# Graph layer over a dense 8192 x 8192 adjacency: x's load moved to the block queue, a buffer split off, tile 0's chunks and the sums of gathered rows reordered

### What is the reference?

```python
def _layernorm(x, axis=-1, eps=1e-5): ...
def _lap_mul(A, x):
    d = 1.0 / jnp.sqrt(jnp.sum(A, axis=-1))
    return d[:, None] * (A @ (d[:, None] * x))

# x 8192x128, adj (A) 8192x8192 float32, sigma 1, k 4
h = jnp.maximum(_layernorm(x, axis=-1), 0.0)
z = _lap_mul(A, h) @ W1 + b1
z = jax.nn.leaky_relu(z, negative_slope=0.1)
sq = jnp.sum(z * z, axis=-1)
d2 = jnp.maximum(sq[:, None] + sq[None, :] - 2.0 * (z @ z.T), 0.0)
S = jnp.exp(-jnp.sqrt(d2 + 1e-10) / (2.0 * sigma))
S = the k largest of each row of S, 0.0 elsewhere
out = x + _lap_mul(S + A, h) @ W2 + b2
```

### What was edited?

The second load of x (parts 1 to 3) is issued by SyncE behind the first four blocks, on the queue of the blocks, with a semaphore of its own; before, ScalarE issued it in its own program. The buffer of h W2's output no longer shares its place with the buffer of the squares, and ScalarE waits for the store of the part before only when it is about to write that buffer. The last slab of z gets PSUM bank 5 for its sum, the squares use banks 6 and 7, and TensorE does the first two chunks of tile 0 before the last squares, ScalarE's work on the last squares comes behind chunk 1. In the last stage VectorE sums the gathered rows of slab s + 1 before the output of slab s, into one of two buffers, and adds the stored partial sums of slab s + 1 behind that output.

```diff
--- before.py
+++ after.py
@@ -198,7 +198,6 @@
         hs = at(r2 + 14336, "hs", [P, QT, D])
         hT = at(r2 + 16384, "hT", [P, QT * P])
         square = at(r2 + 18432, "square", [P, PREP_TILES, D])
-        hw2_out = at(r2 + 18432, "hw2_out", [P, PREP_TILES, D])
         z_lo = at(r2, "z_lo", [P, N], f32r)
         ring_more.append(at(r2, "ring_more1", [P, RING, BLOCK]))
         r3 = room(4 * N)
@@ -211,6 +210,7 @@
         outs = [at(r3 + 16384 + GAT_BYTES + 2048 * i, f"outs{i}", [P, QT, D]) for i in range(2)]
         r4 = room(4 * N)
         y_hi = at(r4, "y_hi", [P, TILES, D], f32r)
+        hw2_out = at(r4 + 8192, "hw2_out", [P, PREP_TILES, D])
         kept_high = [at(r4 + 16384 + 8192 * i, f"kept_high{i}", [P, BLOCK]) for i in range(2)]
         row1 = at(r4, "row1", [P, N])
         part_in = [at(r4 + 2 * GAT_BYTES + 2048 * i, f"part_in{i}", [P, SLAB]) for i in range(GATS)]
@@ -238,7 +238,7 @@
         w_part_lo = [at(r7 + 8192 * i, f"w_part_lo{i}", [P, PART_TILES, D], f32r) for i in range(2)]
         w_part_hi = [at(r7 + 8192 * i + 4096, f"w_part_hi{i}", [P, PART_TILES, D], f32r) for i in range(2)]
         w_late = at(r7 + 8192, "w_late", [P, 2 * PART_TILES, D])
-        near = at(r7, "near", [P, QT, D])
+        near = [at(r7 + 2048 * i, f"near{i}", [P, QT, D]) for i in range(2)]
         v_all = sb("v_all", [P, TILES, 8])
         i_all = sb("i_all", [P, TILES, 8], u32)
         kern = sb("kern", [P, TILES, TOPK])
@@ -282,6 +282,7 @@
         row0_clear = sem("row0_clear")
         small_loaded = sem("small_loaded")
         x_loaded = sem("x_loaded")
+        x_rest_loaded = sem("x_rest_loaded")
         block_loaded = [sem(f"block_loaded{i}") for i in range(LATE_RING)]
         added = sem("added")
         multiplied = sem("multiplied")
@@ -384,6 +385,10 @@
         def split2(k):
             return k, 16 * (loads_in(k % RING) + k // RING + 1), k % RING, k
 
+        def sum_bank(slab):
+
+            return slab % 4 if slab < SLABS - 1 else 5
+
         def slot3(k):
 
             return k % RING if k < EARLY_BLOCKS else (k - EARLY_BLOCKS + RING) % LATE_RING
@@ -463,6 +468,9 @@
                     if loads1[j][3] != "later":
                         wait_alone(sp, multiplied, MULT_CREDIT + mults1.index((loads1[j][0], loads1[j][2])) + 1)
                 sp.dma_start(block1(i), at_blocks[slab, q, :, :]).then_inc(block_loaded[slot1[i]], 16)
+                if i == RING - 1:
+                    sp.dma_start(xn[:, PREP_TILES:TILES, :], x_tiles[:, PREP_TILES:TILES, :]
+                                 ).then_inc(x_rest_loaded, 16)
 
             def slot_free(this):
 
@@ -640,6 +648,8 @@
                     if j < BATCHES - 1:
                         relu(b + 1)
                     wait_alone(act, hw_ps, b + 1)
+                    if part and j == 0:
+                        act.wait_ge(hw2_stored, part * 16)
                     both = bank(5, 2).rearrange("p (c w d) -> p c w d", c=QT, w=2)
                     nc.scalar.activation(hw1[:, ds(b * QT, QT), :], both[:, :, 0, :], ACT.Copy).then_inc(hw_saved, 1)
                     nc.scalar.activation(hw2_out[:, j * QT:(j + 1) * QT, :], both[:, :, 1, :],
@@ -656,6 +666,8 @@
             def y_highs(t):
 
                 if t < QT * 2 + 1:
+                    if t == PREP_SLABS + 1:
+                        act.wait_ge(hw2_stored, 16 * PREPS)
                     y_high(t - 1)
                 elif t > LOW_SLOTS_UNTIL:
                     y_high(t - 1)
@@ -682,12 +694,7 @@
                 if t:
                     root_of(t - 1)
                 if prep:
-                    if t:
-                        wait_alone(act, hw2_stored, t * 16)
                     normalise(t)
-                if t == 0:
-
-                    act.dma_start(xn[:, PREP_TILES:TILES, :], x_tiles[:, PREP_TILES:TILES, :]).then_inc(x_loaded, 16)
                 if prep:
                     prepare(t)
                 if t:
@@ -711,12 +718,12 @@
             def split_squares(slab):
 
                 wait_alone(act, sq_ps, slab + 1)
-                nc.scalar.activation(nsq_col[:, slab * QT:(slab + 1) * QT], bank(6)[:, 0:QT],
+                nc.scalar.activation(nsq_col[:, slab * QT:(slab + 1) * QT], bank(7)[:, 0:QT],
                                      ACT.Copy).then_inc(sq_col_made, 1)
                 group, g = divmod(slab, QT)
                 if g < QT - 1:
                     return
-                nc.scalar.activation(sq_hi[:, :], bank(5), ACT.Copy).then_inc(sq_hi_made, 1)
+                nc.scalar.activation(sq_hi[:, :], bank(6), ACT.Copy).then_inc(sq_hi_made, 1)
                 act.wait_ge(sq_hi_made, group + 1)
                 if group:
                     act.wait_ge(sq_lo_made, group)
@@ -733,7 +740,7 @@
             for k in range(READS2 + 4):
                 if k < READS2:
                     high_parts(split2(k))
-                if k - 3 in start2[1:]:
+                if k - 3 in start2[1:-1]:
                     split_squares(start2.index(k - 3) - 1)
                 if k == 1:
                     root_of(SLABS - 1)
@@ -806,6 +813,8 @@
                                          bank(GROUP_BANKS * (n % 2), size), ACT.Identity, scale=2.0,
                                          bias=nsq_col[:, t:t + 1]).then_inc(score_saved, 1)
                     start += size
+                    if n == 1:
+                        split_squares(SLABS - 1)
                     for part in range(EARLY_PARTS):
                         if n == RUNS[part][0] * NCHUNKS - AHEAD - 2:
                             w_high(part)
@@ -915,7 +924,7 @@
                 first, prep = slab == 0, slab < PREP_SLABS
                 def sweep1():
                     if prep:
-                        dve.wait_ge(x_loaded, 16 if first else 32)
+                        dve.wait_ge(x_loaded if first else x_rest_loaded, 16)
                         xq = xn[:, ds(slab * LT, LT), :]
                         nc.vector.tensor_reduce(mean[:, :], xq, AX.X, ALU.add).then_inc(ln_step, 1)
                         dve.wait_ge(ln_step, slab * 3 + 1)
@@ -970,7 +979,7 @@
                 if group:
                     dve.wait_ge(sq_lo_made, group)
                 dve.wait_ge(sq_hi_made, group + 1)
-                nc.vector.tensor_tensor(rest[:, :], bank(5), sq_hi[:, :], ALU.subtract).then_inc(sq_rest, 1)
+                nc.vector.tensor_tensor(rest[:, :], bank(6), sq_hi[:, :], ALU.subtract).then_inc(sq_rest, 1)
                 dve.wait_ge(sq_picked, group + 1)
                 dve.wait_ge(sq_rest, group + (1 + TURN))
                 nc.vector.scalar_tensor_tensor(parts_sq[:, :], rest[:, :], row_is[:, 2:3], parts_sq[:, :],
@@ -982,7 +991,7 @@
                                                ALU.mult, ALU.add).then_inc(sq_lo_made, 1)
 
             def z_of(slab):
-                up = bank(slab % 4)
+                up = bank(sum_bank(slab))
                 dve.wait_ge(d_row_made, slab + (1 + TURN))
                 products_done(dve, start2[slab + 1])
                 if slab:
@@ -1090,9 +1099,9 @@
                 dve.wait_ge(xs_loaded[slab % GATS], 16 * (slab // GATS + 1))
                 if slab == 0:
                     dve.wait_ge(b2_placed, GATS)
-                else:
-                    dve.wait_ge(outs_made, slab)
-                nc.vector.tensor_reduce(near[:, :, :], gat[slab % GATS][:, :, :, :].rearrange("p c k d -> p c d k"),
+                elif slab >= 2:
+                    dve.wait_ge(outs_made, slab - 1)
+                nc.vector.tensor_reduce(near[slab % 2][:, :, :], gat[slab % GATS][:, :, :, :].rearrange("p c k d -> p c d k"),
                                         AX.X, ALU.add).then_inc(near_made, 1)
 
             def output(slab):
@@ -1104,15 +1113,17 @@
                     t = slab * QT + c
                     ins = nc.vector.scalar_tensor_tensor(outs[slab % 2][:, c, :],
                                                          bank(4 + slab % 2)[:, c * P:(c + 1) * P], deg2[:, t:t + 1],
-                                                         near[:, c, :], ALU.mult, ALU.add)
+                                                         near[slab % 2][:, c, :], ALU.mult, ALU.add)
                 ins.then_inc(outs_made, 1)
 
             add_early(0)
+            sum_near(0)
             for slab in range(SLABS):
                 if slab + 1 < SLABS:
+                    sum_near(slab + 1)
+                output(slab)
+                if slab + 1 < SLABS:
                     add_early(slab + 1)
-                sum_near(slab)
-                output(slab)
 
 
         @block.tensor
@@ -1198,18 +1209,20 @@
 
                 group, g = divmod(slab, QT)
                 pe.wait_ge(zsq_made, slab + 1)
+                if slab == 0:
+                    pe.wait_ge(rowsum_saved, 1)
                 pe.wait_ge(sq_col_made, slab)
                 if g == 0:
                     pe.wait_ge(sq_rest, group + TURN)
```

(17 more changed lines are left out.)

### What does the profiler show before the change?

The page is one execution under the profiler, slowest core; times in us unless marked ns, Lnnn a source line. Parts: engine busy times, 40 slices in busy tenths (PEclk is TensorE's granted clock), DMA queues, the critical chain, the costliest instruction groups (busy, mean ns, idle before and its releaser), DMA issues. The chain is left out here.

```text
span 2924.1 us, 25916 instructions
## 1 busy us (share of the span) xinstructions
PE 2660.3 (91%) x9906; PEld 1673.9 (57%) x9906; DVE 2252.3 (77%) x1080; ACT 1291.6 (44%) x1509; POOL 1099.2 (38%) x678
## 2 busy tenths in 40 slices
PE   2266789999999998988999999999999999899997
PEld 1133334444477776655777777777777777644443
DVE  7787887888798998899888788877878789722233
ACT  1111000000067775545666666766667676512122
POOL 0000000000000010002666666777766666667774
PEclk8688889999999999999999999999999999999999
DMA  9778898999788887001445555555544545799994
GB/s 379 294 277 344 349 385 346 385 386 369 294 347 344 330 324 257 7 1 36 163 166 172 162 158 161 166 175 163 174 156 153 178 154 159 241 348 395 397 396 144
DMA packets 154155, 719.06 MB, mean 246 GB/s; under 512 B 16561, under 2 KB 55730, under 8 KB 74674
## 3 DMA queue, kind: packets, MB, share of 16 engines
q1 hardware_dynamic: 99314, 659.73, 59.5%
q0 software_dynamic: 17408, 33.57, 5.1%
q10 hardware_dynamic: 37312, 24.12, 2.7%
HBM read 683.80 MB, written 33.55 MB: 245 GB/s over the span
## 5 line engine op out<-in xcount | busy, mean ns | idle before, releaser
L580 POOL TENSOR_TENSOR ring_lo<-ring,a_hi 128x1024 fp32r<-128x1024 f32 x320 | 769.5, 2435 | 598.7 <-ACT a_hi L781 598.7
L805 ACT ACTIVATE row<-psum,nsq_col 128x1536 f32<-128x1536 f32 (+1 forms) x384 | 536.2, 1399 | 475.4 <-PE psum L1252 440.6
L1069 DVE MAX8 v_all<-row 128x8 f32<-128x8192 f32 x64 | 556.2, 8691 | 207.7 <-ACT row L805 207.7
L1074 DVE FIND_INDEX8 i_all<-v_all,row 128x8 uint32<-128x8192 f32 x64 | 555.8, 8685 | 0.0
L1245 PE MATMUL psum<-z_hi 128*128 128x512 f32 x1024 | 429.3, 419 | 25.9 <-ACT row L805 24.1
L561 POOL TENSOR_TENSOR diag<-ident,deg 128x512 f32<-128x512 f32 x16 | 30.5, 1906 | 1104.8 <-PE psum L1224 1011.5
L1246 PE MATMUL psum<-z_lo,z_hi 128*128 128x512 f32 x1024 | 405.6, 396 | 0.0
L781 ACT ACTIVATE a_hi<-ring 128x1024 fp32r<-128x1024 f32 x320 | 319.9, 1048 | 6.8 <-PE psum L1277 6.4
L934 DVE TENSOR_TENSOR acc<-acc,ring 128x2048 f32<-128x2048 f32 x114 | 261.9, 2297 | 71.2 <-DMA ring<-at_blocks 66.6
L1249 PE MATMUL psum<-z_hi,z_lo 128*128 128x512 f32 x1024 | 298.2, 393 | 0.0
L1158 PE MATMUL psum<-kept_low,hw 128*128 128x512 f32 x512 | 235.2, 608 | 63.4 <-DVE hw L910 55.9
(11 more groups left out here) (135 smaller groups left out, 3130.3 us busy)
## 6 DMA issues: line engine op xcount, KB each, us to landing
ring<-at_blocks SPq DMA_DIRECT2D x429, 1024.0 KB, 5.1
kept_low<-at_blocks SPq DMA_DIRECT2D x98, 1024.0 KB, 8.2
ring_more<-at_blocks SPq DMA_DIRECT2D x64, 1024.0 KB, 19.4
kept_high<-at_blocks SPq DMA_DIRECT2D x29, 1024.0 KB, 9.2
partials<-part_out POOLq DMA_DIRECT2D x64, 256.0 KB, 4.7
hw_table<-hw_out ACTq DMA_DIRECT2D x4, 1024.0 KB, 7.0
partials<-part_out SPq DMA_DIRECT2D x16, 256.0 KB, 5.5
gat<-x ACTq DMA_DIRECT2D x16, 256.0 KB, 30.4
```

What stands on the lines that cost most here:

```text
L580: nc.gpsimd.tensor_tensor(ring_lo[:, k % RING, here], block[:, here], high3(k, hf).bitcast(f32), ALU.subtract).then_inc(pool_lo_made, 1)
L805: nc.scalar.activation(rows[t % 2][:, start * SLAB:(start + size) * SLAB], bank(GROUP_BANKS * (n % 2), size), ACT.Identity, scale=2.0, bia ...
L1069: nc.vector.max(v_all[:, t, :], rows[t % 2][:, :]).then_inc(max_found, 1)
L1074: nc.vector.max_index(i_all[:, t, :], v_all[:, t, :], rows[t % 2][:, :]).then_inc(row_free, 1)
```

### What were the times without the change?

| what | value |
|---|---|
| median of 3 | 2933.49 us (2927.38 to 2939.66) |
| profiled execution | 2925.95 us, span 2924.1 us |
| TensorE busy | 2660.3 us (91%) |
| VectorE busy | 2252.3 us (77%) |
| ScalarE busy | 1291.6 us (44%) |
| GpSimd busy | 1099.2 us (38%) |
| sums of gathered rows, line 1095 | 16, of 5420 ns each |
| late adds of slabs 3, 4 and 5 (line 1085) begin at | 2642.30, 2663.79, 2685.29 us |
| rate of the DMA in the first 73 us | 379 GB/s |
| searches, lines 1069 and 1074 | 64 each, of 8691 and 8685 ns |

### What was expected?

VectorE's adds were taken to pace the start and TensorE the end, with VectorE pacing the tiles after the boundary. Gains of 15 + 9 - 2 = 22 us gave 2912 us, range 2899 to 2928.

### Faster or slower?

Change in run time: -0.87%.

The kernel after takes 2907.07 us (median of 5 runs, 2904.14 to 2913.85); the kernel before, in 5 runs beside it, 2933.49 us (2927.14 to 2939.66). The ratio is 0.9913, with a 95% interval of 0.9896 to 0.9930: 0.87% faster, about 25 us. The two profiled executions lie closer together, with spans of 2924.1 and 2910.6 us; the first experiment shows how much one execution scatters.

The account below looks back on a forecast made before the run.

Parts of the forecast that it names:

- the start: VectorE's adds in the first slabs: both waits removed, 15 of 18.4 us kept, the rest perhaps becoming waits for blocks.
- the end: Last stage, paced by TensorE: 13 us lost at slab 1's transposes, about 10.5 us gained behind the last product; net 2 lost.
- The wait for the squares: Start: VectorE stands 13.45 us for squares that ScalarE holds back until h W2's first store lands; the own buffer removes it.
- The wait for x: Start: VectorE stands 4.97 us for x; loading it on the new queue removes this wait.
- The boundary: Last slab of z to scores: two of six chunks run earlier, first search about 9 us earlier, and this lasts.
- both named terms: Last stage: TensorE loses 13 us at slab 1's transposes; about 10.5 us leave the chain behind the last product.
- The strongest way to the slower side: Last stage: ScalarE's waits make TensorE stand at every transpose, 30 us or more, giving 2940 us; slower had chance 0.06.

Follow-up runs that it names:

- the first experiment: Kernel before with only x's rest on the block queue and an own buffer for h W2's output: 2920.4 us, ratio 0.9956 (0.9941 to 0.9971).

### Why was the prediction right, and where two of its terms were not?

**The outcome.** The prediction was 2912 us, within 2899 to 2928; the kernel takes 2907.07 us, 0.87% less than before (0.70 to 1.04%). The main cause is the wait of VectorE for the squares of x in slab 1, which is gone: with nothing but h W2's output moved to a buffer of its own, the kernel took 2918.38 us, a ratio of 0.9955 (0.9938 to 0.9972), 13 us of the 25. The rest is the boundary to the scores (alone 0.9970, 9 us) and the last stage (alone 0.9983, 5 us). The three parts alone (start, boundary, end) add up to 0.0044 + 0.0030 + 0.0017 = 0.91%, and together give 0.87%: within their intervals they do not disturb each other. That the time came so near the forecast is in part luck: the start gave 13 us where 15 were counted, the end gained 5 us where 2 were to be lost, and the two misses have opposite signs.

**The wait for the squares (predicted as 13.45 us of the start's 18.4): right.** ScalarE wrote h W2 into the place of the squares, so it had to see the store of part 0 landed before it squared part 1, and VectorE, which paces this stage, stood for it. With the own buffer alone the row sums of slab 1 begin at 114.36 instead of 127.75 us. Of these 13.4 us some 12 arrive at the end of the stage. Both waits stand in slab 1, 25 us apart, and not one slab apart as the prediction said; this changes none of its terms.

In the kernel before the store took 35.8 us to land, where the median of the kernel's four such stores is 7.0 us, as it ran beside the blocks. Packets, MB and share of each queue in the kernel before (q1 carries the blocks, q10 ScalarE's stores and loads), first from 80 to 84 us, then from 86 to 88 us:

```profile
q1 hardware_dynamic: 222, 1.57, 93.1%
q10 hardware_dynamic: 222, 0.11, 9.4%
```

```profile
q10 hardware_dynamic: 844, 0.42, 70.3%
q1 hardware_dynamic: 33, 0.14, 16.9%
```

While both queues have work they get as many packets each, but one's are 7.1 KB and the other's 0.5 KB. Then the block queue runs dry, and the last 0.42 of the store's 1.05 MB pass in under 2 us. It runs dry as VectorE itself stands: SyncE issues no block from 77.4 to 95.0 us, where in the kernel after it issues again at 80.37. So the wait ended only when the blocks in front had all landed, and VectorE's adds were held up by the very loads that fed them. With the buffer of its own VectorE goes on and the blocks flow on: there the store takes longer, 43.1 us from issue to landing in the kernel after, and the only one that waits is ScalarE (11.60 us), beside the adds. DMA of the kernel after from 60 to 105 us:

```profile
q1 hardware_dynamic: 2464, 17.89, 94.3%
q10 hardware_dynamic: 2064, 1.05, 7.7%
```

This is what the Trainium skill states in "DMA: Bandwidth & Descriptors", section "Queues, rings and completion order": each DMA engine takes a packet from one queue after the other. The counts of 222 and 222 agree with it.

**The wait for x (predicted as the other 4.97 us): not gained, and this is the term that failed in the start.** The prediction held that some of the gain may turn into waits for blocks, and kept 15 of 18.4 us; the start measured about 13, and all of it is the buffer: the whole start gave a ratio of 0.9956, the buffer without x's move 0.9955. x's move alone measured 1.0005 (0.9992 to 1.0019); by itself this could not show more, as the squares still waited for the store, which landed at 88.5 us with either place of x. The reason stands in slab 0: VectorE waits 8.7 us for the fifth block, which is behind 3 MB of x on the one queue, and the row sums of slab 0 begin at 63.50 instead of 59.51 us. The DMA engines were already 98% busy in the first 60 us, so the order of the loads moves the wait and does not remove it.

**The boundary (predicted 9 us): right.** The prediction had two of tile 0's six chunks run while z and its squares are made. From the last slab of z to the first search the time fell from 25.06 to 14.88 us (23.47 to 25.69 us in the five kernels with the old boundary), and the change of the boundary alone gave 8.8 us (4.7 to 12.9). Two things add up: the first two chunks, with 7.67 us of TensorE (1164.70 to 1172.37 in the kernel before), no longer stand behind the squares; and from the start of the last squares to the next chunk it is 1.78 instead of 5.05 us, as the matmuls of the squares are faster and TensorE no longer waits 1.80 us for VectorE's part of the squares. (The squares begin 0.80 us later behind z; 7.67 + 3.27 - 0.80 is 10.14 of the 10.18 us.) Part of both is the clock: after TensorE's stand of 4.08 us the granted clock was 0.50 from 1160 to 1169 us, and it is 1.00 in the kernel after, where the same two chunks take 5.04 us without the squares between. The prediction counted 7.67 us of chunks without naming the clock, which the row of tile 0's first matmul (0.77 us) already hinted at, so its 9 us hold some 2.6 us that are clock. The gain is kept, as predicted: from the first search to the last sum of similarities it is 1379.2 to 1379.3 us in all three of the kernel before, that with the boundary changed alone and the kernel after.

**The end (predicted 2 us lost, by 13 us of stand against 10.5 us gained): both named terms right, the sum wrong in sign.** The prediction had VectorE's add of slab 1's partial sums stand behind the sum of its gathered rows. So it did: TensorE stood 13.84 us at the transposes of slab 1 (13.52 us with only the last stage changed), and behind the last add 10.7 us left the chain (16.6 to 5.9). (The prediction's 2626.8 us for that add is 2626.7 by its own terms, which changes nothing.) But with only the last stage changed the kernel was 5 us faster (1.2 to 8.8). What was left out is that the old order had waits of its own: 4.07 us in the kernel before, 3.99 and 4.28 us with the boundary changed alone, 4.1 to 5.5 us in the three others. They come when stored partial sums arrive late: in the kernel before, the load of the sums that VectorE adds at 2788.28 us was issued at 2743.57, 44.7 us earlier. Loads of the window from 2640 to 2800 us, size and median time from issue to landing, in the kernel before and in the kernel after:

```profile
ring_more<-at_blocks SPq DMA_DIRECT2D x29, 1024.0 KB, 20.1
...
part_in<-partials ACTq DMA_DIRECT2D x7, 256.0 KB, 43.9
```

```profile
ring_more<-at_blocks SPq DMA_DIRECT2D x30, 1024.0 KB, 8.5
...
part_in<-partials ACTq DMA_DIRECT2D x8, 256.0 KB, 22.2
```

Before, a block took 20.1 us and a slab of partial sums 43.9 us to land; behind TensorE's stand they take 8.5 and 22.2 us. So the stand pays for part of itself: from the last sum of similarities to the last add it is 345.04 to 351.40 us, 347.0 in the mean, in the five kernels with the old order and 354.80 and 354.50 us in the two with the new one, a cost of 7.6 us instead of 13. Less TensorE's own waits it is 340.95 to 341.51 us in six of the seven, and 343.1 with the boundary changed alone: what the new order costs is its one stand less the waits of the old one. With the kernel after and the adds of all slabs but the last two put back ahead of the sums, the stand was gone, TensorE waited 2.06 and 6.10 us later instead, and the last stage was 3.9 us shorter, not 13.8. That the loads land sooner because the queues run down in the stand, as TensorE frees no slot, and that this removes the later waits, is read from these traces together; no run changed the queues alone.

**The strongest way to the slower side** was that ScalarE, waiting for sum and output of each slab, makes TensorE stand at every transpose, 30 us or more in all. It does not: there is one stand, in the second slab. In the kernel after ScalarE issues its loads in 0.5 to 1.7 us in most slabs, where before many took 10 to 15 us. That this is why the longer chain of ScalarE and VectorE stays within the time of a slab of TensorE is argued, not tested. It was fair as a rival: the one slab in which the issue took 11.95 us (at 2657.56) did delay the next scaling to 2669.56, and with the adds ahead of the sums again an issue of 17.30 us ended in TensorE's wait of 6.10 us.

**Reading single traces.** The two profiled executions differ by 13.5 us, the medians by 26. The adding stage ends within a band of 6 to 8 us from execution to execution of the same code (797.14 to 802.79 us in three kernels with the old start, 783.90 to 792.29 in three with the new), and the first pair of traces took the near ends of the two bands.

### What carries over to other kernels?

A buffer that is shared between a store's source and the next step's work ties an engine to the landing of that store; ask for the landing time in that very stretch (35.8 us in the kernel before) and not for the median (7.0 us). Moving a load to another queue while the DMA engines are 98% busy moves the wait and gives nothing: look for the bytes that are in front of what is needed next. When a new wait of the pacing engine is counted, count also the waits that the old order has and that may go: here a wait of 13.8 us cost about half of that.

### What did the runs show of the hardware?

- Two queues on busy DMA engines shared them by packets, not by bytes: 222 packets of 7.1 KB against 222 of 0.5 KB in 4 us of the kernel before, and in the kernel after 1.05 of 18.95 MB in 45 us for a store with rows of 512 bytes beside block loads. When the block queue was empty, 844 packets of the store passed in under 2 us.
- Issuing a load of 256 KB occupied ScalarE's queue, and ScalarE behind it, for 0.45 us at the least. In the kernel before, where such loads took 44 to 48 us in the median to land, it was 9.7 to 15.5 us for most of them from 2637 to 2770 us.
- A stand of 4.08 us of TensorE was followed by a granted clock of 0.50 over the next 9 us, and the first chunk of tile 0 took 4.7 us in them, against 2.5 us at 1.00 in the kernel after.
